# POOL scales two rows of bT in even chunks, and VectorE keeps the states

**Profiler page.** The page is one execution under the profiler, slowest core; times in us unless marked ns, Lnnn a source line. Parts: engine busy times, 40 slices in busy tenths (PEclk is TensorE's granted clock), DMA queues, the critical chain, the costliest instruction groups (busy, mean ns, idle before and its releaser), DMA issues.

```text
span 967.5 us, 17372 instructions; the slowest of 8 cores (957.8 to 967.5 us)
## 1 busy us (share of the span) xinstructions
PE 838.6 (87%) x6110; PEld 711.0 (73%) x6110; DVE 879.3 (91%) x866; ACT 892.4 (92%) x1678; POOL 821.5 (85%) x626
## 2 busy tenths in 40 slices
PE   4879898893499889997998899899879998997997
PEld 4868777792478766886887688678757876886786
DVE  3688989998899899999999999999999999998997
ACT  4597999978879998999999999999999999999992
POOL 4445685662499999999999999999999999999997
PEclk9597899956699999999999999999999999999999
DMA  9999999981013113211411231123124113111211
GB/s 283 323 338 311 299 307 332 339 313 33 12 36 97 41 49 98 89 48 52 142 41 40 105 94 44 56 88 89 45 55 137 51 44 95 50 42 46 99 57 64
DMA packets 40731, 118.13 MB, mean 122 GB/s; under 512 B 5091, under 2 KB 5091, under 8 KB 33478
## 3 DMA queue, kind: packets, MB, share of 16 engines
q1 hardware_dynamic: 40646, 117.04, 37.7%
HBM read 108.37 MB, written 8.65 MB: 121 GB/s over the span
## 4 chain that ended last, share of the span: by engine, by line
ACT 50%; PE 7%; DVE 3%; issue 2%; POOL 0%; POOLq 0%; DVEq 0%; ACTq 0%
ACT avals L571 24%; ACT bT L565 22%; PE BP L1107 3%; DVE h L904 2%; PE Y L1065 2%; ACT xn L526 2%; PE M L979 1%; ACT delta L551 1%; ACT L553 1%; ACT xnT L538 1%; PE Y L1084 0%; POOL h L497 0%; ACT L549 0%; PE Y L1074 0%; PE Y L1087 0%
## 5 line engine op out<-in xcount | busy, mean ns | idle before, releaser
L497 POOL TENSOR_TENSOR h<-h,crep 128x1024 f32<-128x1024 f32 x256 | 602.9, 2371 | 16.0 <-DVE h L904 5.5
L1107 PE MATMUL BP<-ident,bT 128*128 128x128 f32 x2048 | 324.8, 282 | 58.1 <-DVE h L904 43.3
L565 ACT ACTIVATE bT<-duT,BT 128x512 f32<-128x512 f32 x512 | 359.5, 711 | 7.7 <-PE BP L1107 7.0
L571 ACT ACTIVATE avals<-delta,Aneg 128x512 f32<-128x512 f32 x512 | 357.3, 711 | 0.1
L1107 PEld LDWEIGHTS BP<-ident,bT 128*128 128x128 f32 x2048 | 232.5, 142 | 152.6 <-DVE h L904 80.2
L904 DVE TENSOR_TENSOR_SCAN h<-avals,state,BP 128x512 f32<-128x512 f32 x256 | 309.6, 1263 | 15.4 <-PE BP L1107 12.6
L1065 PE MATMUL Y<-ident,h 128*128 128x128 f32 x2048 | 308.0, 274 | 12.3 <-POOL h L497 12.2
L904 DVE TENSOR_TENSOR_SCAN h<-avals,BP 128x512 f32<-128x512 f32 x256 | 297.0, 1206 | 22.5 <-PE BP L1107 18.4
L1065 PEld LDWEIGHTS Y<-ident,h 128*128 128x128 f32 x2048 | 240.1, 141 | 15.0 <-POOL h L497 14.9
L1044 PEld LDWEIGHTS BP<-xt 128*128 128x128 f32 x384 | 60.9, 235 | 31.1 <-ACT xt L582 30.4
L450 POOL TENSOR_TENSOR bT<-bT 128x1 f32<-128x1 f32 x64 | 12.1, 189 | 83.7 <-DVE bT L845 83.7
(11 more groups left out here) (163 smaller groups left out, 990.3 us busy)
## 6 DMA issues: line engine op xcount, KB each, us to landing
crep<-c_rows SPq DMA_DIRECT2D x128, 256.0 KB, 3.2
h<-in_L_attn_u SPq DMA_DIRECT2D x24, 1024.0 KB, 12.9
avals<-in_L_attn_u SPq DMA_DIRECT2D x23, 1024.0 KB, 12.2
xt<-in_L_attn_u SPq DMA_DIRECT2D x8, 1024.0 KB, 7.2
duT<-in_L_attn_u SPq DMA_DIRECT2D x8, 1024.0 KB, 12.5
bT<-in_L_attn_u SPq DMA_DIRECT2D x7, 1024.0 KB, 11.7
out<-xt SPq DMA_DIRECT2D x7, 1024.0 KB, 5.9
delta<-in_L_ffn_weight SPq DMA_DIRECT2D x1, 1024.0 KB, 19.1
```

What stands on the lines that cost most here:

```text
L497: g.tensor_tensor(hn, hn, crep[:, step % NCREP].unsqueeze(1).to_broadcast([P, NC // 2, L]), ALU.mult).then_inc(prod_done, 1)
L565: ins = a.activation(bT[:, s % NB, i], duT[:, q, i], ACT.Copy, scale=BT[:, q, i, n:n + 1])
L571: a.activation(avals[:, (K * NS + n) % NA, c], delta[:, q, c], ACT.Exp, scale=Aneg[:, c, n:n + 1]).then_inc(a_ready, 1)
L1107: last = t.transpose(BP[unit % NBP][:, j * P:(j + 1) * P], bT[:, buffer, j, c * P:(c + 1) * P], ident[:, :])
```

**Timings so far.**

| what | value |
|---|---|
| median of the timed runs | 972.0 us |
| profiled execution, its time | 969.55 us |
| profiled execution, span of its slowest core (core 3) | 967.5 us |
| busy over the span: PE, DVE, ACT, POOL | 838.6, 879.3, 892.4, 821.5 us |
| 385 to 900 us, idle of POOL before its products and its copies | 12.3 and 3.5 us |
| of that, waiting for DVE's scans | 4.5 and 2.3 us |
| 385 to 900 us, DVE waiting for PE's `BP` | 19.0 us, 43 times, longest 3.3 us |
| 385 to 900 us, PE waiting for POOL's `h` ahead of `Y` | 6.1 us, 4 times, longest 2.8 us |
| 385 to 900 us, PE waiting for ACT's `bT` | 4.3 us, 7 times, longest 1.2 us |
| granted TensorE clock, 385 to 855 us | 1.00 of full speed |

**Task.**

```python
xn = layernorm(x)
delta_r, Bm, Cm = split(xn @ W_x.T, [64, 80])
delta = softplus(delta_r @ W_dt.T + b_dt)
A_bar = exp(delta[..., None] * -exp(log_A))
b_el = delta[..., None] * Bm[:, :, None, :] * xn[..., None]
h[l] = A_bar[l] * h[l - 1] + b_el[l]          # scan over l, 16 states, 512 channels
y = einsum('bldn,bln->bld', h, Cm) + xn * D_param
out = x + y + fake_quant_fp8(xn) @ fake_quant_fp8(weight).T + bias
```

**Change tried.** POOL no longer copies columns into `state`. DVE does it, all four columns of a step in one instruction, right behind the first scan of the next step, in even chunks only; POOL's products in even chunks wait for that copy, those in odd chunks for the scans of their half. In even chunks the four tiles of `bT` of states 5 and 8 are made by POOL, after its products of states 2 and 5, and ScalarE makes those of the other 14 states. Semaphore counts follow.

```diff
+ROWS_BY_POOL = {0: (5, 8), 1: ()}
...
+            def scale_rows(Q, q, n):
+
+                s = Q * NS + n
+                pool.wait_ge(b_ready, (s - NB + 1) * NC)
+                pool.wait_ge(BT_ready, Q + 1)
+                pool.wait_ge(duT_ready, NC * Q + NC)
+                for i in range(NC):
+                    ins = g.tensor_scalar(bT[:, s % NB, i], duT[:, q, i], BT[:, q, i, n:n + 1], 1.0, ALU.mult, ALU.mult)
+                ins.then_inc(bT_by_pool, 1)
...
             def body(kind, K, q):
                 for n in range(NS):
...
                     for half, cs in enumerate(halves_of):
                         hn = h[:, step % NH, cs]
-                        pool.wait_ge(scan_done, NC * step + 2 * half + 2)
                         if q == 0:
-                            g.tensor_copy(state[:, n, cs].unsqueeze(2), hn[:, :, L - 1:L]).then_inc(state_saved, 1)
-                            pool.wait_ge(state_saved, 2 * (K // 2 * NS + n) + half + 1)
+                            pool.wait_ge(state_saved, K // 2 * NS + n + 1)
+                        else:
+                            pool.wait_ge(scan_done, NC * step + 2 * half + 2)
                         g.tensor_tensor(hn, hn, crep[:, step % NCREP].unsqueeze(1).to_broadcast([P, NC // 2, L]),
                                         ALU.mult).then_inc(prod_done, 1)
+                    if n + NB in ROWS_BY_POOL[K % 2]:
+                        scale_rows(K, q, n + NB)
...
-                        if n + 1 < NS:
+                        if n + 1 in ROWS_BY_POOL[K % 2]:
+                            pass
+                        elif n + 1 < NS:
                             make_bT(K, q, n + 1, c)
...
+            def save_state(K, n):
+
+                step = K * NS + n
+                dve.wait_ge(scan_done, NC * (step + 1))
+                v.tensor_copy(state[:, n].unsqueeze(2), h[:, step % NH, :, L - 1:L]).then_inc(state_saved, 1)
...
-                        if q == 1 and c % 2 == 0:
-                            dve.wait_ge(state_saved, 2 * (K // 2 * NS + n) + c // 2 + 1)
+                        if q == 1 and c == 0:
+                            dve.wait_ge(state_saved, K // 2 * NS + n + 1)
...
+                        if c == 0 and n > 0 and q == 0:
+                            save_state(K, n - 1)
+                        if c == 0 and n == 0 and K % 2 == 1:
+                            save_state(K - 1, NS - 1)
...
                         if c == 0:
-                            pe.wait_ge(bT_ready, K * NS + n + 1)
+                            if n in ROWS_BY_POOL[K % 2]:
+                                pe.wait_ge(bT_by_pool, rows_by_pool(K, n) + 1)
+                            else:
+                                pe.wait_ge(bT_ready, rows_made(K, n) + 1)
```

More of the change, by code:

```diff
@@ L314, in build @@
         bT_ready = sem("bT_ready")
+        bT_by_pool = sem("bT_by_pool")
         a_ready = sem("a_ready")
@@ L351, in for_chunks, with rows_by_pool, rows_made @@
             body("last", chunks - 1, 1)
+        def rows_by_pool(K, n=NS):
+            return sum(len(ROWS_BY_POOL[k % 2]) for k in range(K)) + sum(m < n for m in ROWS_BY_POOL[K % 2])
+        def rows_made(K, n):
+            return K * NS + n - rows_by_pool(K, n)
         def events(kind, slot):
@@ L781, in times_x @@
                 bank = take(kind, K, f"turn{i}")
-                wait(dve, bT_ready, (Q - 1) * NS)
+                wait(dve, bT_ready, rows_made(Q - 1, 0) if Q else 0)
+                wait(dve, bT_by_pool, rows_by_pool(Q - 1, 0) if Q else 0)
                 v.tensor_tensor(duT[:, q, i], bank[:, :], xn[:, i], ALU.mult).then_inc(duT_ready, 1)
```

**Forecast.** ScalarE was taken to set the pace, only just, with POOL and DVE close behind. Of the 19.5 us taken off ScalarE, half was counted on, 9 to 10 us, giving 963 us, range 955 to 972.

**After the run.** The kernel now needs 3.0% more time.

| kernel | median, us | ratio to the kernel before (95% interval) |
|---|---|---|
| before | 972.6 (971.8 to 973.3, four runs) | |
| changed | 1000.6 (997.7 to 1007.0, four runs) | 1.0305 (1.0278 to 1.0333) |

The change makes the kernel 3% slower, 28.0 us, outside the range of the prediction. Executions in which one die ran slower than the other are left out of every ratio and median here.

A forecast was written before the change was run, and what follows sets the result against it.

The forecast's parts named there:

- ScalarE sets the pace and loses 32 instructions of 0.61 us, 19.5 us, all on the path; half of that is gained.: ScalarE in even chunks: 32 `bT` instructions leave it, 19.5 us; about half, 9 to 10 us, comes off the time.
- POOL gets 32 instructions that make rows of `bT`, at 0.67 us, and loses 128 copies at 0.26 us, so it ends lighter.: POOL: gains 21.5 us of `bT` instructions, loses 33 us of state copies, and ends 11 to 12 us lighter.
- DVE gets 64 copies at 0.1 to 0.2 us, 6 to 13 us, in its gaps.: DVE: 64 copies of 128x4 add 6 to 13 us, fitting in gaps it has now; POOL's copies took 188 ns.
- The strongest way to the slow side: late hand-overs between POOL and PE, 976 us.: Even chunks: POOL's later products delay PE and scans 3 us at eight hand-overs, 24 us lost against 19.5; slower, chance 0.13.

**Why the prediction was wrong.**

The prediction was 963 us, 9 us faster; the changed kernel took 1000.6 against 972.6 us. The main cause is the copy of the states on VectorE (DVE): it is held up while POOL runs an instruction. Its 64 copies of 128x4 numbers take 131 ns when POOL is at rest and up to 2361 ns when it isn't, 50.7 us in all, of which 42 are waiting; each of the 43 long ones ends within 0.06 us of the end of a POOL instruction. With the copy replaced by a maximum over one element, at the same place and with the same semaphores, each took 121 to 139 ns and the time fell to 983.6 us. And 64 such copies added to the kernel before, of a constant and into a tile nobody reads, raised it from 973.0 to 1014.8 us.

Step by step:

- **ScalarE sets the pace and loses 32 instructions of 0.61 us, 19.5 us, all on the path; half of that is gained.** This step failed too. That ScalarE was full before holds (84.95 of 85 us). But its relief brought almost nothing even without the blocked copies: with each copy made as two maxima, one per half of the state, so that POOL waits little, the kernel took 969.1 us, 0.9983 of the one before with an interval of 0.9957 to 1.0008. A net gain of more than about 4 us (0.43% of 972) doesn't fit that interval. Part of where it went is in that kernel's trace: in 385 to 900 us ScalarE waits 7.0 and 6.7 us for PE's `M` ahead of `dbl` and `delta`, where it had waited 0.9 us; with whole maxima and ScalarE making all of `bT` it waited 0.9 us again. The reading is that the tasks are dealt to fixed slots of the chunk, so that a lighter ScalarE arrives early at the next slot and waits; no run tested it.
- **POOL gets 32 instructions that make rows of `bT`, at 0.67 us, and loses 128 copies at 0.26 us, so it ends lighter.** The rows took 695 ns each, 21.6 us in all, as forecast from the first pass. The sum was right and left out that POOL must now wait for a copy made one scan into the next step. That wait is 5.4 us in each even chunk but the first with the copy unblocked, 3.66 of it in the one step where DVE also takes Y and forms rounding steps, and together with the rows it uses up what the copies had freed. Taking either away closes it: maxima without rows gave 971.4 us, maxima by halves with rows 969.1 us, maxima whole with rows 983.6 us.
- **DVE gets 64 copies at 0.1 to 0.2 us, 6 to 13 us, in its gaps.** This is the step whose failure made the kernel slower. The size came from POOL's own copies (188 ns), which run between POOL's own instructions and so never stand behind one. On DVE the mean was 792 ns, four to eight times the term. DVE, at 80.2 of 85 us before, had no room for 50.7 us, took the lead in the chain of waits (3% before, 27% after), and the even chunks grew by 6.2 to 9.4 us.
- **The strongest way to the slow side: late hand-overs between POOL and PE, 976 us.** In the changed kernel it did not happen: PE waited 0.2 us for POOL's products, and no wait for POOL's `bT` is listed. With DVE so slow, POOL kept up. What the rival named first, POOL starting three scans later, showed as a loss once DVE was free again: with the copies as whole maxima PE waited 14.4 us for POOL's products in 385 to 900 us, against 6.1 before and 4.7 with the maxima by halves.

In sum, of the 28 us the blocked copies are 17 to 18: 17.0 with the rows on POOL (1000.6 to 983.6), and without them 1.8% of 972 us, 17.5 (1.0187 of the kernel before with copies, 1.0007 with maxima). The other 11 or so are the rows and POOL's wait for the whole copy together: with either of them taken away the kernel is level with the one before. Each half of the change by itself also loses: copies on DVE alone 990.6 us, 18 us, rows on POOL with its copies kept 988.4 us, 16 us, as PE then waited 18.1 instead of 6.1 us for POOL's products in 385 to 900 us. What stays open is how much of ScalarE's relief could be had with the slots dealt anew, which wasn't tried, and what holds up the first chunk in the kernel with whole maxima and rows (103.0 us against 98.1).

**What to carry to other kernels.**

Before moving even a tiny instruction to VectorE beside a busy POOL, ask whether that form of instruction needs what POOL holds: its price is then the rest of POOL's running instruction, here 1.2 us on average where every copy began inside one, for 128x4 numbers that need 0.13. A minimum and a maximum far apart in one group of like instructions, and ends that fall on another engine's ends, tell it at once, and a reduction over one element does the same copy without it. And where a kernel deals its work to fixed slots with all engines near full, relief on the fullest engine is worth at most what the next ones leave (here 9 to 10 us were counted on, and not more than 4 can have come): read those first.

**What the runs showed of the hardware that was not expected.**

The wait depends on where in POOL's work a copy begins. In the changed kernel 16 of the 64 copies began while POOL stood idle and took 131 to 147 ns, and the mean of all was 792 ns. In the kernel before with 64 copies of a constant added, all 64 began inside a POOL instruction, and the mean was 1223 ns, though POOL was idle for no less time (38.8 us against 35.0 in 385 to 900 us). The other way round nothing of the kind shows: POOL's products took 2372 ns with the copies and 2371 ns before.

A blocked copy can also miss its turn. The longest one of the changed kernel, on core 2, and POOL on that core (DVE's timeline, then POOL's):

```profile
283.03 5.21 DVE L919 COPY state<-h 128x4 f32<-128x4 f32 x1
```

```profile
281.43 4.70 POOL L518 TENSOR_TENSOR h<-h,crep 128x1024 f32<-128x1024 f32 x2
286.07 2.14 POOL L493 TENSOR_TENSOR xq<-shift,xq 128x1024 bf16<-128x1024 f32 x1
288.39 4.67 POOL L518 TENSOR_TENSOR h<-h,crep 128x1024 f32<-128x1024 f32 x2 [0.17 <-DVE state L919]
```

The copy starts while the first of two products runs and ends at 288.24, with the end at 288.21 of the rounding instruction behind both: three POOL instructions went ahead of it, two of which began after it had. All 64 copies on core 5 took at most 2.36 us, so as a rule the turn comes with the end of the running instruction. The Trainium skill says in SBUF — State Buffer, section "Who interferes with whom", that whoever issues first gets the pair for the whole instruction; the 5.21 us (and one copy of 5.18 us on core 3, two of the 512 on eight cores) show that now and then an instruction that began later, by the recorded starts, goes first.
